# FFN units that run on across the change of batch, LayerNorm-2 tiles finished earlier, and second homes for the last unit's operands, in an adaLN transformer block

### Which function is being tuned?

```python
mod = (silu(c) @ wmod).reshape(2, 6, 1, 512)      # sa, ca, ga, sb, cb, gb; |ga|, |gb| at least 0.25
h = layernorm(x) * (1 + ca) + sa                  # x: (2, 1024, 512), f32
x = x + ga * attention(h, wq, wk, wv, wo)         # 16 heads, rotary, causal
h = layernorm(x) * (1 + cb) + sb
gate, up = h @ w_gate.T, h @ w_up.T               # hidden 2048
x = x + gb * ((silu(gate) * up) @ w_down.T)
```

### What was edited?

The operands of batch 1's first unit are made inside unit 7 and unit 8 starts as any other unit does; the down projection of unit 7 runs inside unit 8. For this T2 gets a buffer of its own, the order of operands changes, and GpSimd and VectorE swap two low parts. LayerNorm 2 of batch 1 goes into units 1 to 6, two tiles each in 5 and 6, with the transposes behind the second half of the down projection. The weight operands' high parts come in two steps (raw, sums), those of unit 1 earlier than before. Unit 15 writes its `hid_hi`, `hid_lo` and `w_dn` to buffers of their own. The out projection goes around four PSUM banks instead of two. The last four tiles are stored one by one, and two V projections move ahead.

```diff
-LOW_POOL, LOW_DVE = (B11, B21, T1, T4), (B22, T2, T3)
+LOW_POOL, LOW_DVE = (B11, T2, T1, B22), (B21, T3, T4)
+LN2_IN = {1: (0,), 2: (1,), 3: (2,), 4: (3,), 5: (4, 5), 6: (6, 7)}
+OUT_BANK = (2, 3, 4, 5)
...
-        w_dn = [sb(f"w_dn{part}", DN, F32R, (136 + 4 * part) * KB) for part in range(2)]
+        w_dn = [[sb(f"w_dn{v}_{part}", DN, F32R, ((136, 144)[v] + 4 * part) * KB) for part in range(2)] for v in range(2)]
...
+        def spare(u):
+            return int(u == NU - 1)
...
             def project_out(n):
-                after(pe, res_done, n - 1)
+                after(pe, res_done, n - len(OUT_BANK) + 1)
...
             for u in range(NU):
                 group(u, 0)
                 group(u, 1)
-                if u not in (0, NJ):
+                if u:
                     down(u - 1, 0, False)
-                if u < NJ:
-                    if u == 0:
-                        released(2 * u, 6)
+                    down(u - 1, 1, False)
+                for i in LN2_IN.get(u, ()):
+                    if i == LN2_IN[u][0]:
+                        pe.wait_ge(res_done, NT + (u - 1) * NI + 1)
                     else:
-                        pe.wait_ge(res_done, NT + (u - 1) * NI + 1)
-                    transpose_xn2(NI + u)
-                if u not in (0, NJ):
-                    down(u - 1, 1, False)
-                if u in (NJ - 1, NU - 1):
-                    for k in range(2):
-                        down(u, k, True)
+                        pe.wait_ge(h2_done, NI + i)
+                    transpose_xn2(NI + i)
+            for k in range(2):
+                down(NU - 1, k, True)
...
             for u in range(NU):                                  # ACT
-                last = u == NJ - 1
-                if u and u != NJ:
+                if u:
                     high_hidden(u - 1, 1)
                     high_dn(u - 1)
+                for i in LN2_IN.get(u - 1, ()):
+                    modulate2(NI + i)
                 leave_group(u, 0)
...
+                if u == 0:
+                    high_raw(1, 0)
+                if u == NJ - 1:
                     high_x(1, B11)
...
             for u in range(NU):                                  # DVE
...
+                if u == NJ - 1:
+                    sum_x(1, T1)
+                    sum_x(1, T2)
                 leave_group(u, 1)
...
             for u in range(NU):                                  # POOL
...
                 if u == NJ - 1:
-                    low_x(1, B11)
-                    low_x(1, B21)
+                    for op in LOW_POOL:
+                        low_x(1, op)
                 low_hidden(u, 0)
```

More of the change, by code:

```diff
@@ L222, in adaln_block @@
         h2 = [sb(f"h2_{b}", NF * S, F32, (32 * b + 16) * KB) for b in range(B)]
-        x_op = [sb(f"x_op{k}", 2 * 2 * TC, F32R, at * KB) for k, at in enumerate((96, 0, 8, 104, 112, 120, 128))]
+        x_op = [sb(f"x_op{k}", 2 * 2 * TC, F32R, at * KB) for k, at in enumerate((96, 0, 112, 104, 8, 120, 128))]
+        t2 = sb("t2", 2 * TC, F32, 160 * KB)
         GU, DN = 2 * NF * HC, NM * D
@@ L228, in adaln_block @@
         w_op = [sb(f"w_op{m}", 2 * 7 * 2 * P, F32R, (164 + 14 * m) * KB) for m in range(NM)]
-        w_dn = [sb(f"w_dn{part}", DN, F32R, (136 + 4 * part) * KB) for part in range(2)]
-        hid_hi = [sb(f"hid_hi{k}", NM * TC, F32R, (16 + 4 * k) * KB) for k in range(2)]
-        hid_lo = [sb(f"hid_lo{k}", NM * TC, F32R, (24 + 4 * k) * KB) for k in range(2)]
+        w_dn = [[sb(f"w_dn{v}_{part}", DN, F32R, ((136, 144)[v] + 4 * part) * KB) for part in range(2)] for v in range(2)]
+        hid_hi = [[sb(f"hid_hi{v}_{k}", NM * TC, F32R, ((16, 48)[v] + 4 * k) * KB) for k in range(2)] for v in range(2)]
+        hid_lo = [[sb(f"hid_lo{v}_{k}", NM * TC, F32R, ((24, 56)[v] + 4 * k) * KB) for k in range(2)] for v in range(2)]
         hidden = [sb(f"hidden{k}", NM * TC, F32, (32 + 4 * k) * KB) for k in range(2)]
@@ L526, in _ @@
             for c in range(NC // B, NC):
[L527 to L531, removed]
+                step = TPC // 2 if c < NC - 1 else 1
+                for t in range(0, TPC, step):
+                    n0 = c * TPC + t
+                    sp.wait_ge(res_done, NT + (NU - 1) * NI + n0 - NI + step)
+                    sp.dma_start(out_rows[c][:, t:t + step, :], x_res[:, n0 * D:(n0 + step) * D].rearrange("p (t d) -> p t d", d=D)
                                  ).then_inc(stored, 16)
-            sp.wait_ge(stored, 16 * (NC // B + 2 * (NC - NC // B)))
+            sp.wait_ge(stored, 16 * (NC // B + 2 * (NC - NC // B - 1) + TPC))
         @block.tensor
@@ L725, in _ @@
             pe.wait_ge(qk_read, NQK)
+            project_v(NT - 2)
             for u in range(2):
                 score_t(0, u)
-            project_v(NT - 2)
+            project_v(NT - 1)
             pe.wait_ge(v_out, NT - TPC)
@@ L772, in project_out @@
                         a0 = (i * NF + f) * P
-                        inst = nc.tensor.matmul(bank[2 + n % 2][:, :], a[b][:, a0:a0 + P], w[b][:, f * D:(f + 1) * D],
+                        inst = nc.tensor.matmul(ps_bank(OUT_BANK[n % len(OUT_BANK)]), a[b][:, a0:a0 + P], w[b][:, f * D:(f + 1) * D],
                                                 start=(k == 0), stop=(k == 3 * NF - 1))
@@ L806, in bank_free @@
                 t = product_bank(m, k)
-                before = u - 1 if u == NJ else u - 2
                 if m == 1 and k > 0:
@@ L810, in bank_free @@
                 elif u == 0:
[L811 to L817, removed]
+                    if t < 2:
+                        pe.wait_ge(h2_done, NI - 1 + t)
+                    elif t in OUT_BANK:
+                        pe.wait_ge(res_done, NT - len(OUT_BANK) + OUT_BANK.index(t) + 1)
+                elif t == 6 and u - 1 in LN2_IN:
+                    pe.wait_ge(h2_done, NI + LN2_IN[u - 1][-1] + 1)
+                elif t == 6 and u == 1:
+                    released(0, 6)
+                elif u == 1:
+                    released(1, (t + 1) % 8)
                 else:
-                    pe.wait_ge(res_done, NT + before * NI + {6: 0, 7: 1, 0: 2, 1: 3}.get(t, t + 2) + 1)
+                    pe.wait_ge(res_done, NT + (u - 2) * NI + {6: 0, 7: 1, 0: 2, 1: 3}.get(t, t + 2) + 1)
             def group(u, m):
                 q, b = 2 * u + m, u // NJ
-                pe.wait_ge(w_op_lo, q + 1)
                 for k, (w, x) in enumerate(PRODUCTS):
+                    if k in (0, 2):
+                        pe.wait_ge(w_op_lo, 2 * q + 1 + k // 2)
                     if m == 0 and u % NJ == 0:
@@ L851, in down @@
                         for m in range(NM):
-                            inst = nc.tensor.matmul(ps_bank(down_bank(k, t)), a[k][:, m * TC + t * P:m * TC + (t + 1) * P],
-                                                    w_dn[part][:, m * D:(m + 1) * D], start=(n == 0), stop=(n == 3 * NM - 1))
+                            inst = nc.tensor.matmul(ps_bank(down_bank(k, t)), a[spare(u)][k][:, m * TC + t * P:m * TC + (t + 1) * P],
+                                                    w_dn[spare(u)][part][:, m * D:(m + 1) * D], start=(n == 0), stop=(n == 3 * NM - 1))
                             n += 1
@@ L1042, in high_x, with high_raw @@
                     act.wait_ge(attn_mm, NT)
-                if x >= T1:
-                    act.wait_ge(x_sums, 4 * b + x - T1 + 1)
+                if x in X_SUM:
+                    act.wait_ge(x_sums, 4 * b + X_SUM[x])
                 nc.scalar.activation(x_part(x, 0), x_source(b, x), ACT.Copy).then_inc(x_op_hi, 1)
-            def high_gu(u, m):
+            def high_raw(u, m):
                 act.wait_ge(gu_in, 16 * (u + 1))
@@ L1052, in high_gu, with high_sums @@
                     act.wait_ge(attn_mm, NI)
-                for first, count, raw in w_pieces(m):
-                    if first == S1:
-                        act.wait_ge(w_sums, 4 * (2 * u + m + 1))
+                for first, count, raw in w_pieces(m)[0:2]:
                     inst = nc.scalar.activation(w_cols(m, 0, first, count).rearrange("p (f q) -> p f q", q=P), raw, ACT.Copy)
                 inst.then_inc(w_op_hi, 1)
+            def high_sums(u, m):
+                first, count, raw = w_pieces(m)[2]
+                act.wait_ge(w_sums, 4 * (2 * u + m + 1))
+                nc.scalar.activation(w_cols(m, 0, first, count).rearrange("p (f q) -> p f q", q=P), raw, ACT.Copy).then_inc(w_op_hi, 1)
             def high_dn(u):
                 act.wait_ge(dn_mul, u + 1)
-                after(act, down_ps, NI * u)
-                nc.scalar.activation(w_dn[0][:, :], dn_st[:, :], ACT.Copy).then_inc(dn_hi, 1)
+                if spare(u):
+                    act.wait_ge(w_op_lo, 4 * NU)
+                else:
+                    after(act, down_ps, NI * u)
+                nc.scalar.activation(w_dn[spare(u)][0][:, :], dn_st[:, :], ACT.Copy).then_inc(dn_hi, 1)
             def high_hidden(u, k):
```

(140 more changed lines are left out.)

24 lines of the change are left out of this document (13 added, 11 removed).

### Where does the old version spend its time?

One profiled execution on the slowest core, in us unless ns is written; L12 is line 12 of the kernel. 1 busy time (PEld: TensorE's weight loads), 2 busy tenths in 40 slices (PEclk: granted clock), 3 DMA queues, 4 the chain that ended last, 5 costly groups with the idle time before them and its releaser, 6 DMA issues. The chain is left out here.

```text
span 1076.7 us, 13757 instructions
## 1 busy us (share of the span) xinstructions
PE 1012.8 (94%) x4785; PEld 739.0 (69%) x4785; DVE 764.7 (71%) x1543; ACT 480.4 (45%) x853; POOL 506.5 (47%) x381
## 2 busy tenths in 40 slices
PE   5999998999999999999998999999969799999996
PEld 4778886555555555546776778788758688888884
DVE  4856674776677677633877788777789788788762
ACT  5533423456555556563644454444442333333220
POOL 1334433325223334322546755656664667666642
PEclk8999998999999999999998999999989899999998
DMA  9363546545536556435011101111101231101102
GB/s 360 108 209 116 170 145 189 130 113 124 122 88 140 116 123 129 94 102 147 34 40 58 40 20 59 60 59 59 59 1 59 85 111 42 53 24 59 59 20 78
DMA packets 36997, 102.36 MB, mean 95 GB/s; under 512 B 8624, under 2 KB 9408, under 8 KB 30912
## 3 DMA queue, kind: packets, MB, share of 16 engines
q1 hardware_dynamic: 31248, 73.69, 21.3%
q10 hardware_dynamic: 5680, 27.79, 11.6%
HBM read 75.76 MB, written 21.11 MB: 90 GB/s over the span
## 5 line engine op out<-in xcount | busy, mean ns | idle before, releaser
L980 ACT ACTIVATE probs<-wide 128x512 f32<-128x512 f32 x288 | 152.4, 601 | 118.8 <-PE wide L633 111.3
L833 PE MATMUL bank<-x_op,w_op 128*128 128x512 f32 x768 | 183.3, 395 | 7.7 <-POOL w_op L1609 6.9
L833 PEld LDWEIGHTS bank<-x_op,w_op 128*128 128x128 f32 x768 | 146.6, 191 | 39.7 <-POOL w_op L1609 7.7
L656 PE MATMUL bank<-probs,v_all 128*33 128x512 f32 (+3 forms) x768 | 137.7, 490 | 0.0
L833 PE MATMUL wide<-x_op,w_op 128*128 128x512 f32 x576 | 135.8, 389 | 0.0
L1542 POOL TENSOR_SCALAR_AFFINE_SELECT probs<-probs 128x512 f32<-128x512 f32 (+1 forms) x80 | 44.0, 550 | 187.1 <-ACT probs L980 187.1
L1609 POOL TENSOR_TENSOR w_op<-gu_st,w_op 128x512 fp32r<-128x512 f32 x64 | 72.4, 1153 | 122.2 <-ACT w_op L1056 122.2
L833 PEld LDWEIGHTS wide<-x_op,w_op 128*128 128x128 f32 x576 | 108.1, 188 | 22.5
L633 PE MATMUL wide<-qk 98*128 98x512 f32 (+3 forms) x384 | 115.9, 363 | 6.0 <-DMA qk<-m_rows 4.8
L1233 DVE CUSTOM_DVE_ANT_0 bank<-bank,mask 128x128 f32<-128x128 f32 (+3 forms) x160 | 78.5, 501 | 44.0 <-PE bank L610 41.9
L610 PE MATMUL bank<-qk 96*128 96x128 f32 (+2 forms) x240 | 87.7, 373 | 2.1 <-DVE negmax_b L1233 1.4
(11 more groups left out here) (160 smaller groups left out, 1908.1 us busy)
## 6 DMA issues: line engine op xcount, KB each, us to landing
qk<-qk_scr ACTq DMA_DIRECT2D x45, 512.0 KB, 7.5
gu_st<-wffn_dram SPq DMA_DIRECT2D x16, 1024.0 KB, 5.1
qk_scr<-roped_hi SPq DMA_DIRECT2D x32, 256.0 KB
qk_scr<-roped_lo SPq DMA_DIRECT2D x32, 256.0 KB
dn_st<-wffn_dram SPq DMA_DIRECT2D x16, 512.0 KB, 3.7
x_t<-x_dram SPq DMA_DIRECT2D x16, 256.0 KB, 6.6
wmod_sb<-wmod_b_dram SPq DMA_DIRECT2D x2, 2048.0 KB, 10.8
o_cols<-x_cols SPq DMA_DIRECT2D x64, 64.0 KB, 2.5
```

The costliest lines, as they stand in the source:

```text
L656: inst = nc.tensor.matmul(bank[half][64 * u:64 * u + DH + 1, q:q + width], v_all[:, v0:v0 + DH + 1], probs[slot % NPB][:, u * TC + c:u * T ...
L833: inst = nc.tensor.matmul(ps_bank(product_bank(m, k)), w_cols(m, wp, w, 1)[:, f * P:(f + 1) * P], x_op[x][:, (2 * xp + f) * TC:(2 * xp + f ...
L980: nc.scalar.activation(probs[slot % NPB][:, u * TC:(u + 1) * TC], exp_bank[n % NW], ACT.Exp).then_inc(exp_done, 1)
```

### What were the times without the change?

| what | value |
| --- | --- |
| median of three runs | 1083.1 us (1079.62 to 1084.29) |
| profiled execution: its own time, its span | 1078.72 us, 1076.7 us |
| busy share of the span: PE, DVE, ACT, POOL | 94%, 71%, 45%, 47% |
| PE busy in 780 to 800, 800 to 820, 820 to 840, 840 to 860 us | 15.31, 15.21, 16.44, 17.77 us |
| PE busy in 900 to 920 us (a unit amid batch 1) | 20.00 us |
| DVE and POOL busy in 900 to 920 us | 15.27 and 13.95 us |
| first FFN product of unit 0; last product of unit 15's down projection ends | 549.04 us; 1072.70 us |
| PE waits in the out projection for the residual sum; just before unit 0 | 3.2 us (2 waits); 0.9 us |
| a weight sum on DVE (`w_sum<-gu_st`): at 776.93 us; at 790.48 us | 0.42 us; 2.18 us |
| low part of an `x_op` or of `hidden` on POOL | 2.4 to 2.8 us |

### What was predicted before the run?

TensorE was taken to bound the kernel (busy 20.00 of 20 us amid a batch), so only its stops count. 43 us to be had - 8 - 3 - 2 = 30 us, taking 1083 to 1053 us, range 1043 to 1064 us.

### Faster or slower?

About level: a run takes 0.49% less time than it did.

The changed kernel took 1077.46 us (median of 12 runs, 1070.6 to 1079.4) beside 1081.68 us of the kernel before (12 runs): ratio 0.9951, 95% interval 0.9931 to 0.9971. That is some 4 us where 30 were forecast. The change did make the kernel faster, by 0.3 to 0.7%, but by far less than forecast. The profiled executions have spans of 1075.7 us (after) and 1076.7 us (before).

A forecast was written before the change was run, and what follows sets the result against it.

The forecast's parts named there:

- The stops to be had: Nearly all TensorE stops the change aims at: 35 us, plus 8 us of slow matmuls, 43 us in all.
- those at the end: Wait before the last unit's own down projection: 6.0 us to be gained, plus 2 us for slow matmuls.
- slow matmuls: First matmuls after a long stop, twelve in 4.45 instead of 2.72 us: 2 us for each of four stops.
- the out projection's gain: Out projection's stops, 4.1 us to be gained; about half returns as waits in unit 0.
- the second transposes in units 5 and 6: Sharing one PSUM bank, they wait for the first's modulation: 3.1 us, twice, 8 us with slow matmuls.
- the change of batch should keep some 3 us of waiting: Unit 7 carries seven more token operands, about 10 us on GpSimd on top of 20; 3 us of waiting stays.
- the far case in which whole units fill up: VectorE and GpSimd crowd each other, five units longer by 10 us, near 1090 us; chance of slower 0.03.
- the 5.3 us of the forecast: Units 0 and 1: waits of 4.2 and 1.1 us and 2 us of slow matmuls gained, 2 us returned.

### Why was the prediction wrong?

**The main cause.** The change does remove the old stops, but it makes two new ones. The prediction priced them at 11 us (8 in units 5 and 6, 3 at the change of batch); measured against units without a stop they cost 36.8 us: 19.7 us in units 5 and 6 (some 2 us of it the transposes themselves), 17.1 us in units 7 to 9. In both, VectorE is late in good part because its operations last as long as GpSimd's beside them, and queues that are taken in order pass the lateness on to TensorE. Moving ScalarE's rounding of the weight sums behind the modulation in units 5 and 6 was enough to bring the changed kernel from 1077.5 to 1065.8 us (0.9951 to 0.9833 of the kernel before); that edit together with leaving out the low parts of batch 1's token operands brought it to 1059.4 us, 0.9772 (a kernel that computes less, inside the range that was forecast, 1043 to 1064 us).

**What was right.** The stops to be had were found, and those at the end and in the out projection were gained: unit 15 with its own down projection fell from 49.28 to 40.95 us (8.3 us, forecast 6.0 and about 2 for slow matmuls), and the stretch from the out projection to the first FFN product from 55.9 to 51.0 us (4.9 us, forecast 4.1). Of the out projection's gain about half was to come back as waits in unit 0, 2 us; 1.9 us did.

**The step that failed first: the second transposes in units 5 and 6, priced at 3.1 us of waiting each and 8 us with slow matmuls.** The mechanism was seen: one PSUM bank, and a modulation that stands on ScalarE behind hid_hi and the down weights. But the sum counted only what came after the down projection in ScalarE's queue and took the queue to be up to date. It was not: the rounding of the next unit's weight sums stood ahead of all that, and had kept ScalarE waiting 8.2 us for VectorE, whose two normalisations took 2.4 us each instead of 0.55. The waits were 7.1 and 6.5 us, with 1.4 us for VectorE's residual sum ahead of one and slow matmuls behind (24 took 6.91 instead of 5.60 us). With the weight sums behind the modulation each wait was 1.6 us, under the 3.1 us that were forecast. With a second bank instead, no wait for the modulation was left and the kernel took 1067.4 us; what remained was VectorE's lateness, which held the next transposes for up to 3.1 us.

That ScalarE's queue carried the stop is shown by these two runs. The share of the long normalisations is an estimate from the timeline: at 0.55 us each VectorE would have come to the weight sums 3.8 us earlier, about half of the 7.1 us. No run made the normalisations shorter. That GpSimd made them long is read from the traces: 21 of 21 ended 0.28 or 0.29 us after the GpSimd operation beside them.

**The step that failed second: "the change of batch should keep some 3 us of waiting".** Units 7 to 9 kept 17.1 of 19.3 us, 11.1 us of it waits. The prediction counted GpSimd's work in unit 7 (30 us in a unit of 30) and left out VectorE's. VectorE's operand sums, weight sums and low parts there were long beside GpSimd's operations, and the residual sums of 0.68 us that free the PSUM banks stood between them. The low part of the token operand B21 took 2.83 us, and 1.21 us once GpSimd's four low parts were left out; the four weight sums took 6.8 us, then 1.7. The crowding of the two engines was named in the prediction, with the price of a weight sum (2.18 instead of 0.42 us), but only as the far case in which whole units fill up; it should have been a term of the sum for the units in which both engines get more to do.

The Trainium skill, page SBUF — State Buffer, section Who interferes with whom, states that a VectorE instruction with two SBUF inputs contends with a GpSimd instruction that reads SBUF, that `tensor_scalar` can do so in its two-port modes, that the later one blocks in full, and that one with a single SBUF input does not contend outside those modes. The traces here agree: sums of two SBUF tiles went from 1.2 to 2.8 us and the normalisation from 0.55 to 2.4 us beside GpSimd, while residual sums, with one input in PSUM, stayed at 0.68 us.

**Order or load at the change of batch?** Both, and they can't be told apart to the end. With the residual sums moved ahead of the weight sums and the low parts the same work gained 1.9 us in units 7 to 9, as the wait moved from the sums to the low part of the sixth token operand, T3 (7.2 us): the order alone is not the cause. With GpSimd's four low parts of batch 1's token operands left out units 7 and 8 fell from 76.95 to 71.0 us, with VectorE's three out as well to 67.1, and 7.3 us of stops were left although these seven operations had gone: they are not the whole either. By the timeline, what was left came from small operations that ended with GpSimd's (four columns took 2.32 us instead of 0.15) and from the order on ScalarE (T3 and T4 are rounded behind weight sums that wait for VectorE). That order was not tried by itself.

**The smaller terms.** Units 0 and 1 came down by 4.6 us, near the 5.3 us of the forecast (4.2 and 1.1 us of waits and 2 us of slow matmuls, less the 2 us that came back). Of the 6.7 us that they still have over units without a stop, 1.9 us are the out projection's residual sums and 2.5 us four short waits for other results of VectorE and ScalarE (0.6 to 0.7 us each); the rest was not divided further. Units 2 to 4 hardly changed (93.63 to 93.47 us): the transposes' waits there went (1.9 us), and 1.8 us of waits for residual sums that free PSUM banks came in their place.

### What carries over to other kernels?

When a stop is taken away by moving work into units that run without one, add up every engine in those units, at the lengths that its operations have beside its neighbour and not alone: VectorE had spare time here at 1.2 us for an operation, and none at 2.8 us (busy for 19.34 of 20 us). A chain through an engine that takes its queue in order is priced from what stands ahead of it, also from operations that have nothing to do with the chain but wait for an engine that is late. Where a small release (a residual sum of 0.68 us that frees a bank) stands behind long work, look at both: here the long work was needed next, and putting the release first gained only 1.9 us.

### What did the runs show of the hardware?

A VectorE operation's recorded length can be nearly all waiting: four columns took 0.15 us alone and 2.32 us beside a GpSimd operation of 2.38 us, ending within 0.03 us of it. So when an operation begins can matter more than how much it does: the normalisation took 0.77 us when it met the last 0.5 us of a GpSimd operation and 2.43 us when it met the start of one. GpSimd's own operations grew less: the low part of `hidden`, 128x1024, took 2.4 us amid batch 1, and the low parts of the token operands, of the same size, 2.9 to 3.4 us at the change of batch.
